# A selective scan's output summed in channel-by-token layout, by identity matmuls instead of transposes, on 8 NeuronCores

## The chip, the cores and the metric

The kernel runs on the 8 cores of one Trainium2 chip. Each core has its own engines: TensorE (PE in the profile, PEld for its weight loads), VectorE (DVE), ScalarE (ACT), GpSimd (POOL) and SyncE (SP, which issues the DMAs here). The metric is the device time of the slowest core in microseconds (us). No core waits for another.

## The reference, cut to what matters

Two layers in float32 on x of shape (4, 1024, 128). The first is a Mamba block: layernorm, RMS norm, in projection to u and z (256 channels each), causal convolution with 4 taps and silu on u, dt from u by a low-rank projection and softplus with limits, b and c by projections and tanh (16 states), then

```python
da = exp(dt[..., None] * a);  db = (dt * u)[..., None] * b[:, :, None, :]
h = da_t * h + db_t                      # for every token, channel and state
y = einsum('bds,bs->bd', h, c_t)         # summed over the 16 states
y = (y + u * d) * silu(z)
y = y @ out_proj_w + out_proj_b
x = x + layernorm(residual + y)          # residual: the normed x
```

The second layer is a mixture of experts: gate logits for 8 experts, the two best weighted by softmax, relu(x @ W1) @ W2 for each expert, the weighted sum, layernorm and residual.

## The kernel before

A core has 512 tokens of one sequence. The scan of a sequence's second half needs the state after its first half, so each core also gets the 512 tokens before its own and reduces them to the state that the scan starts with (the loop with `reach`, lines 584 to 597, 980 to 1005, up to about 72 us). Channels lie on the partitions, in two halves of 128 (`H` = 2).

The own tokens are then scanned in two sub-blocks, `SUB = (384, 128)`. For each sub-block and each of the 16 states there is one step n (`STEPS` = 32, `j, s = divmod(n, states)`):

- POOL makes db = dt u b (L474), ACT makes da = exp(dt a) (L663).
- `scan(n)` on DVE: one scan instruction over both channel halves (L1016).
- `spread_c(n)` on PE: c of this state copied to all partitions by a bf16 matmul with a one-hot matrix (L752), in one of two banks `CB`. It waits for the product of step n-2.
- `times_c(n)` on DVE: the product of the scanned state with c into one of three buffers `hc` (L1026).
- `sum_y(n)` on PE: the product added to the PSUM tensor `Y`. Here it is added transposed: for each tile of 128 tokens and each channel half one PE transpose of 128 x 128, accumulating, so that `Y` holds tokens by channels (6 transposes a step for 384 tokens, 2 for 128). At step 12 (`SKIP_AT`) u times d is added in the same way. All transposes are issued on L674, in the helper `transpose`.

When a sub-block's 16 steps are done, `take_y` on ACT copies `Y` to SBUF (L603), `transpose_y` on PE transposes it back to channels by tokens, and `times_z` on DVE multiplies it with silu(z) from PSUM (L1033). `silu_z` (L974) makes silu(z), doubled, for all 512 tokens in one DVE instruction. `project_out` (L789), `add_x0` (L1039), two layernorms (`stats`, `center`, with `rstd` on POOL), `transpose_x1`, `gate`, the routing arithmetic on DVE and the experts follow: `expert_in` (L819), `relu` (L629, L625), `expert_out` (L831), `mix` (L1109).

Every engine has a fixed program order. The pieces of the rest of sub-block 0 are put among the scan steps of sub-block 1 by the table `WHEN`: each name has a number for j = 0 and one for j = 1. `run(pieces, s, s + 1)` issues, at step s of sub-block 1, the pieces whose number lies in that interval, sorted. Numbers from 16 on come after the last step. On DVE, step n issues `scan(n)`, `times_c(n - 1)` and then the pieces; on PE `spread_c(n)`, the pieces and then `sum_y(n - 1)`. ACT and POOL run some steps ahead (`ACT_LEAD` = 3, `LEAD` = 4). `keep_clock` issues matmuls of zeros whose result nobody reads, 8 and 16 of them in sub-block 1.

`Y` has two PSUM banks. `y_at` puts sub-block 0 in both and sub-block 1 in the second; `CHAIN`, the first bank, takes the results of the small matmuls after the scans.

Of the kernel before, what the change touches and what calls it, by code (L numbers as in the profile page):

```python
# [8 lines left out]
ALU = mybir.AluOpType  # L9
# [4 lines left out]
P = 128  # L14
T = 512
# [44 lines left out]
def mamba_moe(nc, x_before, x_own, first_w, tap_cols, tap_rows, rest_w, w1, w2, out, taps, states, n_exp, inner, d_ff):  # L60
# [31 lines left out]
    with ExitStack() as ctx:  # L92
# [77 lines left out]
        ysb = [trow[:, H * AT[j]:H * AT[j] + SW[j]] for j in range(SUBS)]  # L170
# [21 lines left out]
        y_at = [0, T]  # L192
# [33 lines left out]
        y_taken, yT_done, g_ready, proj_done, r_ready, r_centered, x1_ready, xc_ready, xn1T_done, xn1T_taken = (  # L226
            sem(n) for n in ("y_taken", "yT_done", "g_ready", "proj_done", "r_ready", "r_centered", "x1_ready",
# [77 lines left out]
        def yT_of(j, h):  # L305

            if H * SUB[j] <= T:
                return CHAIN[:, h * SUB[j]:(h + 1) * SUB[j]]
            return [CHAIN, GB][h][:, 0:SUB[j]]
# [17 lines left out]
        def run(pieces, begin, end):  # L327
# [14 lines left out]
            "relu": list(zip((8, 10, 12, 15, 16.3, 16.6, 16.9, 17.2), (17.4 + 0.2 * e for e in range(n_exp)))),  # L342
            "expert_out": list(zip((11, 13.5, 16.1, 16.5, 16.7, 17.1, 17.3, 17.5), (17.7 + 0.2 * e for e in range(n_exp)))),
            "mix": list(zip((12.5, 16.1, 16.3, 16.5, 16.7, 17.1, 17.3, 17.5), (17.7 + 0.2 * e for e in range(n_exp)))),
# [136 lines left out]
        def _(act):  # L481
# [151 lines left out]
            pieces += [(*WHEN["take_y"], take_y), (*WHEN["take_xn1T"], take_xn1T), (*WHEN["exp_logits"], exp_logits)]  # L633
# [36 lines left out]
        def _(pe):  # L670
# [84 lines left out]
            def add_to_y(j, src, begin, end):  # L755

                for t in range(ST[j]):
                    for h in range(H):
                        at = y_at[j] + t * inner + h * P
                        bank_full = (at + P) % T == 0 or (t == ST[j] - 1 and h == H - 1)  # L760
                        last = transpose(Y[:, at:at + P], src(h, t), start=begin and at % T == 0, stop=end and bank_full)
                last.then_inc(ysum_done, 1)

            def sum_y(n):
                j, s = divmod(n, states)
                pe.wait_ge(hc_done, n + 1)
                if s == 0 and j:
                    pe.wait_ge(y_taken, j)
                prod = product(n)
                if s == SKIP_AT:  # L770
                    pe.wait_ge(ud_ready, H)
                    add_to_y(j, lambda h, t: tile(part(half(ud, h), j), t), False, False)
                add_to_y(j, lambda h, t: tile(prod[:, h * SUB[j]:(h + 1) * SUB[j]], t), s == 0, s == states - 1)
# [444 lines left out]
```

## Time and profile before

| | |
|---|---|
| median of 3 runs | 171.39 us (171.08 to 171.65) |
| the profiled execution | 171.73 us, span of its slowest core 169.4 us |
| spans of the eight cores | 167.4 to 169.4 us |
| mean granted TensorE clock of the cores | 0.759 to 0.775 |

The span runs from the first to the last instruction of a core; the rest of the execution's time lies around it. The trace is that of core 7. The granted clock is a share of 2.4 GHz: 0.50 is the 1.2 GHz level.

```profile
PE   5749999972791004017677677895798989999970
DVE  0843633979987899999999999999999895755742
ACT  0053489366899997775647745559206823333320
POOL 4454030159999969999977789100349200110082
```

These lines cut the span in 40 equal slices; a digit is the engine's busy share in tenths. The first 72 us are input, projections and the state before the own tokens. Slices 17 to 26 are the scans of sub-block 0, slices 27 to 33 those of sub-block 1 with the work of sub-block 0 among them, and the rest is the experts.

### The profile page before, as it was taken

To read this page: it belongs to the slowest core of one execution; us is meant where nothing else is said; L and a number is where in the kernel's file an instruction comes from. 1 tells how busy PE (TensorE), PEld (TensorE's weight loads), DVE (VectorE), ACT (ScalarE), POOL (GpSimd) and SP (SyncE) were. 2 spreads that over 40 slices of the span, in tenths; PEclk is the share of its full clock that TensorE was granted. 3 is DMA by queue.
4 is the path that set the end of the run, shared out by engine and by line. 5 is a ranking of instruction groups with operands and counts; after the bars stand their busy time and mean duration, and the time that the engine had idled before them with its cause. 6 is when DMAs were issued, how large, how long until landed. Compare 5 with 4: busy or idle time off the path is not lost.

```text
span 169.1 us, 2624 instructions; the slowest of 8 cores (167.4 to 169.4 us)
## 1 busy us (share of the span) xinstructions
PE 117.7 (70%) x508; PEld 71.5 (42%) x508; DVE 133.6 (79%) x295; ACT 93.5 (55%) x221; POOL 90.8 (54%) x94
## 2 busy tenths in 40 slices
PE   5749999972791004017677677895798989999970
PEld 2224433320220001005456446675356667778970
DVE  0843633979987899999999999999999895755742
ACT  0053489366899997775647745559206823333320
POOL 4454030159999969999977789100349200110082
PEclk9975999998555555555555555569999999999998
DMA  3930004999956950610000000000000000000002
GB/s 108 209 142 0 0 3 62 272 324 283 327 242 139 382 225 0 203 47 0 0 0 0 2 0 0 4 2 0 0 2 2 4 0 2 0 4 0 0 2 62
DMA packets 3849, 12.91 MB, mean 76 GB/s; under 512 B 341, under 2 KB 1877, under 8 KB 2810
## 3 DMA queue, kind: packets, MB, share of 16 engines
q1 hardware_dynamic: 3834, 12.75, 24.8%
q14 instruction: 11, 0.09, 0.2%
q8 instruction: 4, 0.07, 0.2%
HBM read 12.43 MB, written 0.33 MB: 75 GB/s over the span
## 4 chain that ended last, share of the span: by engine, by line
PE 32%; issue 21%; DVE 20%; ACT 18%; DMA 4%; DVEq 1%; ACTq 1%; SPq 1%; POOLq 0%; POOL 0%
PE Y L674 8%; PE G L831 8%; PE HT L819 7%; DVE hs L1016 6%; DVE hc L1026 5%; DMA fw<-first_w 4%; ACT Y L590 4%; PE G L703 3%; ACT G L590 2%; DVE early L948 1%; DVE db L999 1%; ACT CB L590 1%; PE G L743 1%; PE G L692 1%; ACT e_x L509 1%
## 5 line engine op out<-in xcount | busy, mean ns | idle before, releaser
L674 PE MATMUL Y<-fw,hc 128*128 128x128 f32 x128 | 29.4, 379 | 14.1 <-DVE hc L1026 14.0
L674 PEld LDWEIGHTS Y<-fw,hc 128*128 128x128 f32 x128 | 21.9, 199 | 24.6 <-issue 23.9
L474 POOL TENSOR_TENSOR db<-dtu,b_bc 128x768 f32<-128x768 f32 x16 | 29.1, 1852 | 4.3 <-DVE hs L1016 3.9
L455 POOL TENSOR_TENSOR db<-dtu,b_bc 128x1024 f32<-128x1024 f32 x8 | 19.6, 2452 | 3.4 <-DVE dtu L961 1.8
L831 PE MATMUL G<-w_sb,hT 128*128 128x128 f32 x128 | 17.4, 279 | 0.3 <-ACT hT L625 0.3
L819 PE MATMUL HT<-xn1T,w_sb 128*128 128x384 f32 (+1 forms) x64 | 16.9, 386 | 0.0
L831 PEld LDWEIGHTS G<-w_sb,hT 128*128 128x128 f32 x128 | 15.7, 191 | 1.0 <-issue 0.4
L387 POOL TENSOR_SCALAR rs_r<-mv_r 128x3 f32<-128x3 f32 (+1 forms) x2 | 0.6, 282 | 28.8 <-DVE mv_r L863 28.8
L452 POOL TENSOR_TENSOR db<-dtu,b_bc 128x512 f32<-128x512 f32 x8 | 10.2, 1274 | 8.4 <-DMA b_bc<-b_rows 8.4
L629 ACT ACTIVATE hT<-HT 128x384 f32<-128x384 f32 x16 | 7.7, 489 | 11.9 <-PE HT L819 11.9
L1016 DVE TENSOR_TENSOR_SCAN hs<-HT,db 128x770 f32<-128x770 f32 x8 | 14.0, 1754 | 0.0
L1016 DVE TENSOR_TENSOR_SCAN hs<-G,db 128x770 f32<-128x770 f32 x8 | 14.0, 1750 | 0.0
L590 ACT ACTIVATE Y<-early,rw 128x512 f32<-128x512 f32 x16 | 10.4, 681 | 5.1 <-DVE early L948 4.4
L743 PE MATMUL G<-xnT,fw 128*128 128x512 f32 x4 | 4.1, 1132 | 12.6 <-ACT th L536 12.6
L474 POOL TENSOR_TENSOR db_last<-dtu,b_bc 128x256 f32<-128x256 f32 x16 | 12.6, 826 | 0.0
L654 ACT ACTIVATE carry<-hs 128x2 f32<-128x2 f32 x16 | 3.3, 204 | 16.3 <-DVE hs L1016 16.3
L1016 DVE TENSOR_TENSOR_SCAN hs<-early,db_last 128x258 f32<-128x258 f32 x16 | 12.1, 762 | 0.1
L1109 DVE SCALAR_TENSOR_TENSOR acc<-G,comb,acc 128x128 f32<-128x128 f32 x28 | 8.5, 346 | 3.8 <-PE G L831 3.8
L999 DVE SCALAR_TENSOR_TENSOR db<-Y,db 128x512 f32<-128x512 f32 x16 | 10.4, 686 | 0.7 <-ACT Y L590 0.6
L663 ACT ACTIVATE early<-dt,rw 128x128 f32<-128x128 f32 x32 | 10.9, 392 | 0.0
L819 PEld LDWEIGHTS HT<-xn1T,w_sb 128*128 128x128 f32 x64 | 9.7, 191 | 2.6 <-issue 0.2
L1026 DVE TENSOR_TENSOR hc<-hs,CB 128x768 f32<-128x768 f32 (+1 forms) x16 | 10.6, 663 | 0.1
(174 smaller groups left out, 258.6 us busy)
## 6 DMA issues: line engine op xcount, KB each, us to landing
b_bc<-b_rows SPq DMA_DIRECT2D x6, 1024.0 KB, 9.1
b_bc<-b_rows SPq DMA_DIRECT2D x4, 512.0 KB, 6.2
w_sb<-w SPq DMA_DIRECT2D x2, 1024.0 KB, 19.2
rw<-rest_w SPq DMA_DIRECT2D x1, 513.5 KB, 8.6
convk<-tap_cols SPq DMA_DIRECT2D x1, 512.0 KB, 8.1
fw<-first_w SPq DMA_DIRECT2D x1, 327.0 KB, 7.0
xt<-x_before SPq DMA_DIRECT2D x1, 256.0 KB, 3.1
xt<-x_own SPq DMA_DIRECT2D x1, 256.0 KB, 4.2
```

Source lines behind the costliest of these rows:

```text
L452: last = gp.tensor_tensor(half(big(db, s), 0), half(dtu[BEFORE], 0), b_bc[:, s * T:(s + 1) * T], ALU.mult)
L455: last = gp.tensor_tensor(halves(big(db, s)), halves(dtu[BEFORE][:, :]), b_bc[:, s * T:(s + 1) * T].unsqueeze(1).to_broadcast([P, H, T]), ...
L474: gp.tensor_tensor(halves(flat_db(n))[:, :, 1:], of_sub(dtu[OWN], j), part(b_bc[:, s * T:(s + 1) * T], j).unsqueeze(1).to_broadcast([P, H, ...
L590: last = ac.activation(reach(s, h), later[:, h * (T + 1):h * (T + 1) + T], ACT.Exp, scale=rest("a_log", h * states + s, 1))
L663: last = ac.activation(halves(flat_decay(n))[:, h, 1:], part(half(dt, h), j), ACT.Exp, scale=rest("a_log", h * states + s, 1))
L674: return mm(dst, src, first("ident"), start=start, stop=stop, is_transpose=True)
L819: mm(hidden(j, e, k), w1_sb[:, e * d_ff + k * P:e * d_ff + (k + 1) * P], xn1T[j][:, :], start=True, stop=True).then_inc(w1_done, 1)
L831: last = mm(tile(EO[n % 2], t), tile(hT[n % 2][:, k * SUB[j]:(k + 1) * SUB[j]], t), w2_sb[:, (e * FH + k) * P:(e * FH + k + 1) * P], start ...
L999: last = ve.scalar_tensor_tensor(half(big(db, s), h), reach(s, h), 1.0, half(big(db, s), h), ALU.mult, ALU.mult, accum_out=carry[:, s * H ...
L1016: ve.tensor_tensor_scan(flat_hs(n), flat_decay(n), flat_db(n), 0.0, ALU.mult, ALU.add).then_inc(scan_done, 1)
L1026: ve.tensor_tensor(halves(product(n)), halves(flat_hs(n))[:, :, 1:], CB[n % 2][:, 0:SUB[j]].unsqueeze(1).to_broadcast([P, H, SUB[j]]), ALU ...
L1109: last = ve.scalar_tensor_tensor(tile(acc[j], t), y, weight, tile(acc[j], t), ALU.mult, ALU.add)
```

## The change

`sum_y` adds the product to `Y` by a matmul with the identity as the weights and the product as the moving operand, so `Y` holds channels by tokens, the layout of the product: two matmuls of 384 columns a step in sub-block 0, one of 256 in sub-block 1, and as many with u times d at step 12. `take_y` and `transpose_y` go, with their semaphores; `times_z` reads `Y` itself. The sum of sub-block 1's first step now waits for `times_z` of sub-block 0 (`g_ready`), as both use the second bank. `silu_z` moves from step 1 of sub-block 1 to step 3 of sub-block 0. In `WHEN` most numbers get one less.

```diff
-            def take_y(j):
-                act.wait_ge(ysum_done, states * (j + 1) + j + 1)
-                for a in range(0, SW[j], T):
-                    b = min(a + T, SW[j])
-                    last = ac.activation(ysb[j][:, a:b], Y[:, y_at[j] + a:y_at[j] + b], ACT.Copy)
-                last.then_inc(y_taken, 1)
...
+        def y_of(j, h):
+
+            at = h * T if H * SUB[j] > T else T + h * SUB[j]
+            return Y[:, at:at + SUB[j]]
...
-            "take_y": (0, 16.05), "transpose_y": (1, 16.2), "times_z": (2, 16.2), "project_out": (3, 16.4),
-            "add_x0": (4, 16.4), "rstd_r": (4.5, 16.4), "add_x": (6, 16.6), "rstd_y": (6.5, 16.6),
-            "silu_z": (1, LAST + 1), "keep_clock": (5, 6),
-            "transpose_x1": (7, 16.8), "take_xn1T": (7, 16.8), "gate": (9, 17), "rank": (10, 17), "exp_logits": (10, 17.25),
-            "weigh": (11, 17.2),
-            "expert_in": list(zip((8, 10, 12, 15, 16.3, 16.6, 16.9, 17.2), (17.4 + 0.2 * e for e in range(n_exp)))),
...
-            "expert_out": list(zip((11, 13.5, 16.1, 16.5, 16.7, 17.1, 17.3, 17.5), (17.7 + 0.2 * e for e in range(n_exp)))),
-            "mix": list(zip((12.5, 16.1, 16.3, 16.5, 16.7, 17.1, 17.3, 17.5), (17.7 + 0.2 * e for e in range(n_exp)))),
+            "times_z": (1, 16.05), "project_out": (2, 16.2), "add_x0": (3, 16.25), "rstd_r": (3.5, 16.3),
+            "add_x": (5, 16.6), "rstd_y": (5.5, 16.6), "keep_clock": (4, 5),
+            "transpose_x1": (6, 16.8), "take_xn1T": (6, 16.8), "gate": (8, 17), "rank": (9, 17), "exp_logits": (9, 17.25),
+            "weigh": (10, 17.2),
+            "expert_in": list(zip((7, 9, 11, 14, 16.3, 16.6, 16.9, 17.2), (17.4 + 0.2 * e for e in range(n_exp)))),
...
+            "expert_out": list(zip((10, 12.5, 15, 16.5, 16.7, 17.1, 17.3, 17.5), (17.7 + 0.2 * e for e in range(n_exp)))),
+            "mix": list(zip((11.5, 15.1, 16.3, 16.5, 16.7, 17.1, 17.3, 17.5), (17.7 + 0.2 * e for e in range(n_exp)))),
...
             def sum_y(n):
...
                 pe.wait_ge(hc_done, n + 1)
                 if s == 0 and j:
-                    pe.wait_ge(y_taken, j)
+                    pe.wait_ge(g_ready, j)
...
+                if together:
+                    last = mm(Y[:, T:T + H * SUB[j]], first("ident"), prod, start=first_of_sub, stop=last_of_sub)
+                else:
+                    for h in range(H):
+                        last = mm(y_of(j, h), first("ident"), prod[:, h * SUB[j]:(h + 1) * SUB[j]],
+                                  start=first_of_sub, stop=last_of_sub)
...
             def times_z(j):
                 dve.wait_ge(zs2_ready, 1)
+                dve.wait_ge(ysum_done, (states + 1) * (j + 1))
                 for h in range(H):
-                    dve.wait_ge(yT_done, H * (j + 1) if H * SUB[j] <= T else H * j + h + 1)
-                    last = ve.tensor_tensor(g[j][:, h * SUB[j]:(h + 1) * SUB[j]], yT_of(j, h), part(half(zs2, h), j), ALU.mult)
+                    last = ve.tensor_tensor(g[j][:, h * SUB[j]:(h + 1) * SUB[j]], y_of(j, h), part(half(zs2, h), j), ALU.mult)
...
                 if n and n != states:
                     times_c(n - 1)
+                if n == 3:
+                    silu_z()
```

## Rows read from the trace of the kernel before

**Rows 1.** The page, part 1: busy us (share of the span), x instructions.
```profile
PE 117.7 (70%) x508; PEld 71.5 (42%) x508; DVE 133.6 (79%) x295; ACT 93.5 (55%) x221; POOL 90.8 (54%) x94
```

**Rows 2.** Busy time by stretch: us, PE, PEld, DVE, ACT, POOL, granted clock, DMA, GB/s.
```profile
76.90:107.20 30.30, 21.98 (x84) 15.29 (x84) 30.30 (x25) 17.82 (x52) 25.93 (x21) 0.50 0.00 0
...
112.10:128.60 16.50, 12.67 (x80) 8.19 (x80) 15.79 (x42) 7.70 (x33) 4.89 (x8) 0.98 0.00 1
128.60:140.80 12.20, 11.30 (x70) 8.29 (x69) 11.35 (x32) 6.57 (x23) 3.87 (x4) 1.00 0.01 1
140.80:164.60 23.80, 23.41 (x168) 20.35 (x166) 13.69 (x56) 8.78 (x21) 5.12 (x10) 1.00 0.00 1
```

**Rows 3.** Timeline of sub-block 0's scans: start us, us, engine, instruction, x count, [idle before].
```profile
79.22 1.75 DVE L1016 TENSOR_TENSOR_SCAN hs<-G,db 128x770 f32<-128x770 f32 x1
79.45 1.51 PE L674 MATMUL Y<-fw,hc 128*128 128x128 f32 x6 [0.68 <-DVE hc L1026]
80.75 0.53 PE L752 MATMUL CB<-c,onehot 128*128 128x384 bf16 x1
80.89 0.93 DVE L1026 TENSOR_TENSOR hc<-hs,G 128x768 f32<-128x768 f32 x1
81.74 1.75 DVE L1016 TENSOR_TENSOR_SCAN hs<-HT,db 128x770 f32<-128x770 f32 x1
```

**Rows 4.** Groups by form: x count, busy us, mean ns, idle before.
```profile
L674 PE MATMUL Y<-fw,hc 128*128 128x128 f32 x128 | 29.2, 376 | 14.2 <-DVE hc L1026 14.1
L831 PE MATMUL G<-w_sb,hT 128*128 128x128 f32 x128 | 17.4, 279 | 0.3 <-ACT hT L625 0.3
L819 PE MATMUL HT<-xn1T,w_sb 128*128 128x384 f32 x32 | 12.0, 497 | 0.0
L819 PE MATMUL HT<-xn1T,w_sb 128*128 128x128 f32 x32 | 4.9, 275 | 0.0
```

**Rows 5.** Timeline of PE among the experts.
```profile
145.17 1.50 PE L831 MATMUL G<-w_sb,hT 128*128 128x128 f32 x12
146.51 1.46 PE L819 MATMUL HT<-xn1T,w_sb 128*128 128x384 f32 x4
147.80 1.50 PE L831 MATMUL G<-w_sb,hT 128*128 128x128 f32 x12
```

**Rows 6.** PE's timeline, then busy time by stretch, where the clock rises.
```profile
107.23 1.51 PE L674 MATMUL Y<-fw,e_x 128*128 128x128 f32 x6 [0.79 <-DVE hc L1026]
...
110.14 1.49 PE L674 MATMUL Y<-fw,hc 128*128 128x128 f32 x6
...
112.00:113.00 1.00, 0.84 (x6) 0.87 (x7) 0.89 (x3) 1.00 (x6) 0.00 (x0) 0.69 0.02 8
113.00:114.00 1.00, 1.00 (x11) 0.76 (x8) 1.00 (x3) 0.50 (x2) 0.00 (x0) 1.00 0.00 0
```

**Rows 7.** DVE's timeline between the two sub-blocks.
```profile
112.12 0.95 DVE L1026 TENSOR_TENSOR hc<-hs,CB 128x768 f32<-128x768 f32 x1
...
114.50 1.22 DVE L974 SCALAR_TENSOR_TENSOR zs<-th,zf 128x1024 f32<-128x1024 f32 x1
115.63 0.69 DVE L1016 TENSOR_TENSOR_SCAN hs<-early,db_last 128x258 f32<-128x258 f32 x1
116.24 0.39 DVE L1026 TENSOR_TENSOR hc<-hs,CB 128x256 f32<-128x256 f32 x1
116.55 0.55 DVE L1033 TENSOR_TENSOR convk<-Y,zs 128x384 f32<-128x384 f32 x1
...
119.46 0.56 DVE L1039 TENSOR_TENSOR r<-Y,x0b 128x384 f32<-128x384 f32 x1
```

**Rows 8.** PE's timeline: first expert-in, the last sum, after it, the last expert-out.
```profile
128.68 1.53 PE L819 MATMUL HT<-xn1T,w_sb 128*128 128x384 f32 x4
...
141.43 0.60 PE L674 MATMUL Y<-fw,hc 128*128 128x128 f32 x4
...
143.43 1.46 PE L819 MATMUL HT<-xn1T,w_sb 128*128 128x384 f32 x4
149.37 0.30 PE L674 MATMUL Y<-fw,r 128*128 128x128 f32 x1
163.88 0.68 PE L831 MATMUL G<-w_sb,hT 128*128 128x128 f32 x4 [0.28 <-ACT hT L625]
```

**Rows 9.** DVE's timeline: a scan of 258 columns beside POOL's products.
```profile
122.84 1.13 DVE L1016 TENSOR_TENSOR_SCAN hs<-early,db_last 128x258 f32<-128x258 f32 x1
```

More of the change, by code:

```diff
@@ L168, in two @@
             return [sb(f"{name}{j}", per_token * tokens[j]) for j in range(SUBS)]
-        ysb = [trow[:, H * AT[j]:H * AT[j] + SW[j]] for j in range(SUBS)]
         g = [convk[:, H * AT[j]:H * AT[j] + SW[j]] for j in range(SUBS)]
@@ L191, in mamba_moe @@
         XT = [GB, Y[:, 0:T]]
-        y_at = [0, T]
         z_at = [GB[:, :], GB[:, :]]
@@ L225, in mamba_moe @@
             sem(n) for n in ("da_done", "db_done", "scan_done", "carry_saved", "cbc_done", "hc_done", "ysum_done"))
-        y_taken, yT_done, g_ready, proj_done, r_ready, r_centered, x1_ready, xc_ready, xn1T_done, xn1T_taken = (
-            sem(n) for n in ("y_taken", "yT_done", "g_ready", "proj_done", "r_ready", "r_centered", "x1_ready",
+        g_ready, proj_done, r_ready, r_centered, x1_ready, xc_ready, xn1T_done, xn1T_taken = (
+            sem(n) for n in ("g_ready", "proj_done", "r_ready", "r_centered", "x1_ready",
                              "xc_ready", "xn1T_done", "xn1T_taken"))
@@ L753, in spread_c @@
                    start=True, stop=True).then_inc(cbc_done, 1)
[L755 to L762, printed above, removed]
@@ L764, in sum_y @@
             def sum_y(n):
                 j, s = divmod(n, states)
+                first_of_sub, last_of_sub = s == 0, s == states - 1
+                together = H * SUB[j] <= T
                 pe.wait_ge(hc_done, n + 1)
                 if s == 0 and j:
-                    pe.wait_ge(y_taken, j)
-                prod = product(n)
+                    pe.wait_ge(g_ready, j)
                 if s == SKIP_AT:
                     pe.wait_ge(ud_ready, H)
-                    add_to_y(j, lambda h, t: tile(part(half(ud, h), j), t), False, False)
@@ L773, in sum_y @@
-                add_to_y(j, lambda h, t: tile(prod[:, h * SUB[j]:(h + 1) * SUB[j]], t), s == 0, s == states - 1)
-            def transpose_y(j):
-                pe.wait_ge(y_taken, j + 1)
-                pe.wait_ge(z_taken, H)
+                    for h in range(H):
+                        last = mm(y_of(j, h), first("ident"), part(half(ud, h), j), start=False, stop=False)
+                    last.then_inc(ysum_done, 1)
+                prod = product(n)
+                if together:
+                    last = mm(Y[:, T:T + H * SUB[j]], first("ident"), prod, start=first_of_sub, stop=last_of_sub)
+                else:
+                    for h in range(H):
+                        last = mm(y_of(j, h), first("ident"), prod[:, h * SUB[j]:(h + 1) * SUB[j]],
+                                  start=first_of_sub, stop=last_of_sub)
@@ L778, in transpose_y, with project_out @@
+                last.then_inc(ysum_done, 1)
+            def project_out(j):
+                pe.wait_ge(g_ready, j + 1)
                 if j:
                     pe.wait_ge(route, ROUTE * (j - 1) + 1)
-                for h in range(H):
-                    for t in range(ST[j]):
-                        yT = transpose(tile(yT_of(j, h), t), ysb[j][:, t * inner + h * P:t * inner + (h + 1) * P])
-                    yT.then_inc(yT_done, 1)
-            def project_out(j):
-                pe.wait_ge(g_ready, j + 1)
@@ L834, in expert_out @@
                 return of
-            pieces = [(*WHEN["transpose_y"], transpose_y), (*WHEN["project_out"], project_out),
+            pieces = [(*WHEN["project_out"], project_out),
                       (*WHEN["keep_clock"], lambda j: keep_clock(KEEP[j], half(HT, 0))),
```

10 lines of the change are left out of this document (3 added, 7 removed).

## The prediction

> **What bounds the kernel now.** I read the page first. VectorE (DVE) is busy 79% of the span, TensorE (PE) 70%, and the chain of waits is mixed [rows 1]. A mean over stages says little, so next came busy time by stretch [rows 2]. From 76.9 to 107.2 us (the scans of the first 384 tokens, "stage A") DVE is busy all 30.3 us, PE 22.0 at a granted clock of 0.50, the 1.2 GHz level. From 112.1 to 128.6 DVE still has 15.8 of 16.5 us. In 128.6 to 140.8 both are nearly full (PE 11.3, DVE 11.4 of 12.2). From 140.8 to 164.6 PE has 23.4 of 23.8 us at clock 1.00: the experts. So the order is DVE, DVE, both, PE. An edit on the ScalarE (ACT) side is off the path; one that costs DVE before 128 us or PE after it is on it.
>
> The timeline of stage A [rows 3] shows the period: scan 79.22, product with C 80.89, next scan 81.74, so 1.67 + 0.85 = 2.52 us a step and no gap. PE sums a step's product in six transposes, 79.45 to the C spread at 80.75: 1.30 us for 6 x 128 columns, 0.217 each, 2.0 cycles a column at 1.2 GHz. With the spread of C (384 bf16 columns, about 0.32 in the stream) PE needs 1.63 of each 2.52 us.
>
> **The price of an identity matmul.** The change replaces 6 transposes of 128 columns by 2 matmuls of 384. The columns are equal, but not the passes. By form [rows 4], the transposes of L674 have one record a call (16 steps x 6 + 16 x 2 = 128). L819 is called 16 times at 384 columns in the code and has 32 records, and 16 times at 128 with 32; L831 is called 64 times and has 128. An f32 matmul that isn't a transpose is two passes. Their stream [rows 5]: L831 starts at 145.17 and L819 behind it at 146.51, so 12 passes of 128 columns take 1.34 us (0.112 each); the next L831 starts at 147.80, so 4 passes of 384 take 1.29 (0.322 each). That is 2.0 cycles a column and pass at 2.4 GHz (granted clock 1.00 there [rows 2]). So a sum in stage A costs 4 x 0.322 = 1.29 us at the high level (2.57 at the low one) instead of 0.67 (1.30); in the second scans, 256 columns in one matmul, 2 x 0.214 = 0.43 instead of 2 x 0.11 = 0.22. The skip term at step 12 costs the same again.
>
> **Part 1, stage A.** At the low level PE would need 2.57 + 0.32 = 2.89 us of a 2.52 us step: no gap at all. Does the clock stay low? After a stretch without gaps (eighteen transposes and two spreads from 107.23 on) the granted clock went from 0.50 to 0.69 and then 1.00 by 113 us [rows 6]. The new sums are without gaps from 76.9 on, so I expect the rise within the first steps, about 82 us. Until then PE loses 0.37 us a step. The product of step n needs the spread of C that stands behind the sum of n-2; that spread now ends 1.8 us after the product n-2 and will end 3.1 us after it, and is wanted after 2 x 2.52 - 0.93 = 4.1 us. Slack 1.0 us (2.1 with the inserted silu), three to six steps. Cost 0 (bounds 0 and 5, the second if the clock never rises: stalls from step 8 on, 8 x 0.36, and a skip sum of 2.57 less slack). At the high level a step needs 1.45 of 2.52 us, which is cover enough.
>
> The silu of z goes in after step 3: one DVE instruction, 114.50 to 115.63, so 1.13 us [rows 7], on a DVE without gaps. It is not hidden: everything behind it moves by +1.13. It reads two SBUF operands, as the scan at 122.84 does, which took 1.13 instead of 0.69 beside POOL's products [rows 9], and POOL is busy then too; bounds 1.13 and 1.6, I take 1.13.
>
> **Part 2, from the last product of stage A to the experts.** Times here are those of the trace of before; the shift of 1.13 is added at the end. The product of step 15 ends at 113.07 [rows 7]. PE: sum 14 runs 112.13 to 113.42, the spread, sum 15 to 114.77, landed at 114.95. On DVE silu is gone, so it comes to z x y at 114.51 and waits until 115.05: 0.54 idle where it had none. (Before, silu of 1.13 covered the copy of y by ACT and the transposes back; removed with them: 3 ACT copies and 8 transposes, none seen as a DVE wait here.) z x y takes 0.93 as before (116.55 to 117.48) and ends at 116.0. On PE the sum of step 16 now waits for it (new: both use the same banks), 0.43, then a spread, then the out projection, 12 x 0.112 = 1.34, landed at 118.15. DVE has two scans and two products (0.60 and 0.32 each) until 117.83, waits 0.39 and starts the residual add at 118.22. Before: 119.46 [rows 7]. So 1.24 earlier, with one scan step fewer behind it. From there both programs have the same pattern, one step shifted: layernorm, 24 clock-keeping matmuls, x1. The first expert matmul moves from 128.68 [rows 8] to 127.40. With the 1.13 that is 128.53: the experts start where they did, and DVE has one step more to do beside them.
>
> **Part 3, PE from there to the last sum.** Expert-in 4 x 1.29 = 5.16; expert-out 3 x 1.34 = 4.02 (expert 2 is now inside the scans); gate 0.66 (six passes of 0.11); ten sums and the skip term 11 x 0.43 = 4.73; eight spreads 0.5. Together 15.1 us. Gaps: PE waits once for the product of step 26 (0.6, DVE is in the routing arithmetic) and 0.3 at step 28. End 143.3. DVE would be done with the last product at 141.3 and waits about 0.4 for its spread; it no longer sets the pace. Before, the last sum ended at 141.87, and with expert-out 2 and the transposes back PE was at the fifth expert-in at 143.43 [rows 8]. Now the order puts the second out projection ahead of that expert-in, and nothing lies between it and its wait for z x y: landing 0.15, 0.49 of DVE, 0.1 of signalling, so 0.74 idle. Then 0.45 and 1.29: 145.84, where before expert-out 3 started at 145.17: +0.67. Before had 0.35 of small gaps around the transpose at 149.37 [rows 8], of which the earlier chain saves most: +0.32. From there everything is PE order, unchanged: 12 and 4 records alternating, last expert-out at 163.88 [rows 8].
>
> **Sum.** +1.13 (silu) + 0.32 (PE) = +1.45; a schedule made from clean durations misses small stalls, I add 0.15: +1.6. The profiled execution took 171.73 us (span 169.4), so 173.3; the median of the runs shown is 0.34 below it: **173.0 us**, 0.9% slower. Cross-check: PE gets 10 or 11 sums x 0.21 = 2.2 more in its bound stretch, plus 0.7 of wait, less 0.2 of transposes and about 1.1 of old gaps: +1.6.
>
> One rule of the Trainium skill speaks against denser matmuls. The trace shows PE busy 23.4 of 23.8 us at granted clock 1.00 in the expert stretch [rows 2]. The skill, "TensorE: Matmul & The Clock Gate", Part 1, says that once three cores of a die run dense matmuls the die drops to 13/16 of the clock. By that rule, an estimate, the sum would be 7 us more. By the trace it doesn't happen here, and the change adds density only at 80 to 112 us, to 1.45 of 2.52.
>
> **Rivals.**
> (a) The identity sums cost what transposes cost, one pass. Then z x y starts at 114.51, the residual add at 117.4 (0.8 earlier than above), PE isn't full during the scans (2.2 less), the last sum ends 140.9, out projection and fifth expert-in end 143.3, 1.9 before today's 145.17: -1.9 + 1.13 = -0.75 us, **171.39 - 0.75 = 170.6 us**. It decides from one point: whether L674 keeps one record a call. Against it: 64 calls, 128 records of L831.
> (b) The added passes fill today's gaps (PE's 0.9 in 128.6 to 140.8, 0.4 after) and the 0.5 and 0.4 of DVE waits don't come, since ACT's row is freer: +0.2, 171.6. For it: PE's busy time is modelled and may be overstated. Against: the stream rates leave 8% gaps at most.
> (c) The clock stays at the low level through stage A: +5 on top, 178. For it: it did so with 73% busy. Against: [rows 6], and there PE was denser than in the rest of the stage.
> (d) In-order coupling: PE waits for DVE products and DVE for spreads that stand behind expert-out, in turn, four or five times 0.3, with silu slowed by POOL (0.45): +1.5 on top, 174.5.
> (e) The dense stretches get a granted clock of 0.81, all else as forecast: 30 us of PE-bound time become 37, 180. Against: 1.00 throughout.
>
> **How the numbers follow.** Forecast 0.62 (its own range 172.2 to 173.9); (a) 0.07 and a faster order that I don't see 0.04; (b) 0.13; (c) 0.04; (d) 0.08; (e) 0.02. 0.3% (0.5 us) is about what a measurement of this kernel can tell from no change. Faster 0.11, same 0.14, slower 0.75. The range reaches from inside (b) to (d): 171.5 to 174.6.
>
> **What would show it.** L674's transposes gone and the sum's line with 4 records a step in stage A and 2 after; clock 1.00 from about 82 us and DVE without gaps to the end of stage A, about 1.1 us later than now; a DVE wait for PE ahead of z x y and of the residual add; the first expert-in within 0.4 us of 128.6; PE with under 1.2 us of gaps from there to the last sum and a gap of 0.7 ahead of the second out projection. I am wrong if the experts start clearly earlier, or if the sums of the second scans cost 0.22 each.

## The result, and the profile after

| | before | after |
|---|---|---|
| median | 171.41 us (171.08 to 171.65) | 175.68 us (174.6 to 176.02) |
| the profiled execution | 171.73 us, span 169.4 us | 175.72 us, span 174.0 us |
| mean granted clock of the cores | 0.759 to 0.775 | 0.855 to 0.870 |

The ratio is 1.024, interval 1.0192 to 1.0287: 4.3 us slower. The forecast was 173.0 us (1.6 slower), its range ended at 174.6. The direction was right, the size was not.

The page of the changed kernel, part 1, to be held against [rows 1], and of part 2 the granted clock in the 40 slices (9 is 0.9 or more, 5 the 1.2 GHz level):

```profile
PE 120.2 (69%) x468; PEld 66.1 (38%) x468; DVE 134.9 (78%) x295; ACT 92.3 (53%) x218; POOL 91.6 (53%) x94
PEclk9985899998555555555999999999999999999997
```

PE has 2.5 us more of busy time although the clock was higher, DVE 1.3 more. Neither gives 4.3; the places have to be found by stage. Groups by form (records, busy us, mean ns, idle before):

```profile
L762 PE MATMUL Y<-hc,fw 128*128 128x384 f32 x64 | 26.7, 546 | 12.1 <-DVE hc L1009 12.1
L759 PE MATMUL Y<-hc,fw 128*128 128x256 f32 x32 | 9.8, 395 | 2.8 <-DVE hc L1009 1.5 <-DVE convk L1016 1.2
```

32 calls of 384 columns have 64 records, 16 calls of 256 have 32: two passes each, where the transposes of L674 in [rows 4] had one. Busy time by stretch (us, PE, PEld, DVE, ACT, POOL, granted clock, DMA, GB/s), to be held against [rows 2]:

```profile
77.50:84.00 6.50, 6.50 (x12) 3.48 (x13) 6.50 (x6) 3.23 (x9) 6.50 (x4) 0.55 0.00 0
84.00:109.20 25.20, 16.23 (x49) 7.28 (x48) 25.20 (x21) 14.53 (x42) 19.69 (x17) 1.00 0.00 0
...
130.00:146.70 16.70, 16.25 (x92) 11.99 (x90) 13.60 (x36) 8.26 (x28) 4.48 (x5) 1.00 0.00 1
146.70:150.00 3.30, 1.99 (x10) 1.36 (x10) 1.26 (x5) 0.43 (x1) 0.00 (x0) 1.00 0.01 2
150.00:169.20 19.20, 18.89 (x140) 16.78 (x138) 11.56 (x47) 7.04 (x18) 5.10 (x10) 1.00 0.00 1
```

Three things are to be seen here. PE without gaps lifts the clock at about 83 us, and from then on it is 1.00. DVE has no gap in stage A (6.50 of 6.50, 25.20 of 25.20). And between 146.7 and 150 PE, the bound of that part, is busy 1.99 of 3.30 us.

The timeline of the changed kernel's core 7 (start us, us, engine, instruction, x count, [idle before]):

```profile
73.07 1.76 DVE L999 TENSOR_TENSOR_SCAN hs<-HT,db 128x770 f32<-128x770 f32 x1
...
82.28 1.52 DVE L957 SCALAR_TENSOR_TENSOR zs<-th,zf 128x1024 f32<-128x1024 f32 x1
83.72 1.75 DVE L999 TENSOR_TENSOR_SCAN hs<-HT,db 128x770 f32<-128x770 f32 x1
...
113.92 0.94 DVE L1009 TENSOR_TENSOR hc<-hs,CB 128x768 f32<-128x768 f32 x1
114.15 1.53 PE L762 MATMUL Y<-hc,fw 128*128 128x384 f32 x4 [0.49 <-DVE hc L1009]
...
117.18 1.02 DVE L1016 TENSOR_TENSOR convk<-Y,zs 128x384 f32<-128x384 f32 x2 [0.82 <-PE Y L762]
118.35 0.67 PE L759 MATMUL Y<-hc,fw 128*128 128x256 f32 x2 [1.22 <-DVE convk L1016]
118.92 1.56 PE L772 MATMUL Y<-rw,convk 128*128 128x128 f32 x12
120.65 0.56 DVE L1022 TENSOR_TENSOR r<-Y,x0b 128x384 f32<-128x384 f32 x1 [0.61 <-PE Y L772]
...
129.99 1.52 PE L802 MATMUL HT<-xn1T,w_sb 128*128 128x384 f32 x4
...
137.07 1.51 PE L802 MATMUL HT<-xn1T,w_sb 128*128 128x384 f32 x4
138.85 0.67 PE L759 MATMUL Y<-hc,fw 128*128 128x256 f32 x2 [0.27 <-DVE hc L1009]
...
145.81 1.03 PE L759 MATMUL Y<-hc,fw 128*128 128x256 f32 x4
148.15 0.68 PE L772 MATMUL Y<-rw,convk 128*128 128x128 f32 x4 [1.31 <-DVE convk L1016]
149.96 1.50 PE L814 MATMUL G<-w_sb,hT 128*128 128x128 f32 x12
168.49 0.68 PE L814 MATMUL G<-w_sb,hT 128*128 128x128 f32 x4 [0.28 <-ACT hT L614]
```

The first scan of the own tokens starts at 73.07, in the trace of before at 72.53:

```profile
72.53 1.76 DVE L1016 TENSOR_TENSOR_SCAN hs<-HT,db 128x770 f32<-128x770 f32 x1
131.50 0.17 DVE L1061 COPY lg<-Y 128x24 f32<-128x24 f32 x1
132.61 0.17 DVE L1070 TENSOR_TENSOR lex<-lg,lmax 128x24 f32<-128x24 f32 x1
133.62 0.68 DVE L1016 TENSOR_TENSOR_SCAN hs<-early,db_last 128x258 f32<-128x258 f32 x1
```

(The three other rows are used further down.) Nothing ahead of that scan was changed, and it starts anywhere from 69.3 to 73.1 us on the cores and executions seen. So the landmarks of all kernels are **counted from the start of the first scan** (rows keep the time of their trace); counted so, the cores of an execution agree within 0.02 us in after and within 0.1 in most kernels, and small edits can be read from one execution. There are three exceptions: in before, with and without the longer lead tried below, one core (4) is 0.2 ahead of the other seven, as its last product of stage A has no wait of 0.2 for a spread; in the kernel with silu's move alone the cores lie 0.2 apart; and one kernel below has its cores in two groups, which are told apart there. (The profiled execution of one kernel had four cores over 400 us longer than the others; all its rows are from the others.) The last expert-out starts at 163.88 - 72.53 = 91.35 before [rows 8] and at 168.49 - 73.07 = 95.42 after: +4.07. The last sum is done at the start of its row plus four passes of 0.214, 145.81 + 0.86 = 146.67; before, what stood there was done at 143.43 [rows 8]. The step from one landmark to the next:

| step | before | after | forecast difference | measured |
|---|---|---|---|---|
| first scan to the end of the last product of stage A | 40.54 | 41.79 | +1.13 | +1.25 |
| to the residual add | 6.39 | 5.79 | -1.24 | -0.60 |
| to the first expert-in | 9.22 | 9.34 | -0.04 | +0.12 |
| to the last sum done (before: expert-out 2 and the transposes back too) | 14.75 | 16.68 | +1.15 | +1.93 |
| to expert-out 3 (145.17, 149.96) | 1.74 | 3.29 | +0.80 | +1.55 |
| to the last expert-out | 18.71 | 18.53 | -0.35 | -0.18 |
| sum | 91.35 | 95.42 | +1.45 | +4.07 |

The signs are as forecast but for one of 0.1, and the misses all go one way: 0.12 + 0.64 + 0.16 + 0.78 + 0.75 + 0.17 = 2.62.

The time of an execution is not the span of its slowest core, and the difference depends on the kernel: 171.73 - 169.4 = 2.3 us before, 175.72 - 174.0 = 1.7 after. Over all the runs below it is 2.3 to 2.4 on average in the three kernels that sum by transposes alone, 1.7 to 1.8 where both sub-blocks are summed by identity matmuls and 1.5 to 1.6 where only the first is. What makes this difference stays open. For the reader it means that a landmark compared with that of before overstates what the time will show by about 0.6 to 0.8 us, while kernels with the same kind of sums can be compared as they are. For the change that makes 3.5 out of 4.07; the measured 4.3 has an interval of 3.3 to 4.9 and can't tell the two apart.

### The profile page after: what moved, and what is told of

The parts are those of the page before. It is cut to its first block, busy times and chain, and to the rows that moved or that the text cites. A ratio compares the mean times of both kernels' runs of the same rounds, so it can differ in the third digit from the quotient of the medians.

```text
span 174.0 us, 2533 instructions; the slowest of 8 cores (171.6 to 174.0 us)
## 1 busy us (share of the span) xinstructions
PE 120.2 (69%) x468; PEld 66.1 (38%) x468; DVE 134.9 (78%) x295; ACT 92.3 (53%) x218; POOL 91.6 (53%) x94
## 4 chain that ended last, share of the span: by engine, by line
PE 30%; issue 23%; DVE 22%; ACT 15%; DMA 5%; DVEq 1%; SPq 1%; ACTq 1%; POOLq 0%; POOL 0%
PE G L814 8%; DVE hs L999 6%; PE Y L762 6%; PE HT L802 6%; DVE hc L1009 5%; DMA convk<-tap_cols 5%; ACT Y L586 4%; PE G L692 4%; PE Y L759 2%; ACT G L586 2%; DVE early L931 1%; DVE db L982 1%; ACT CB L586 1%; PE Y L772 1%; PE G L732 1%
## 5 line engine op out<-in xcount | busy, mean ns | idle before, releaser
L762 PE MATMUL Y<-hc,fw 128*128 128x384 f32 x64 | 26.7, 546 | 12.1 <-DVE hc L1009 12.1
L470 POOL TENSOR_TENSOR db<-dtu,b_bc 128x768 f32<-128x768 f32 x16 | 30.1, 1904 | 4.8 <-DVE hs L999 4.4
L762 PEld LDWEIGHTS Y<-hc,fw 128*128 128x128 f32 x64 | 12.4, 210 | 24.4 <-issue 20.4
L759 PE MATMUL Y<-hc,fw 128*128 128x256 f32 x32 | 9.8, 395 | 2.8 <-DVE hc L1009 1.5
```

Of the source, the lines that this page charges most:

```text
L470: gp.tensor_tensor(halves(flat_db(n))[:, :, 1:], of_sub(dtu[OWN], j), part(b_bc[:, s * T:(s + 1) * T], j).unsqueeze(1).to_broadcast([P, H, ...
L759: last = mm(Y[:, T:T + H * SUB[j]], first("ident"), prod, start=first_of_sub, stop=last_of_sub)
L762: last = mm(y_of(j, h), first("ident"), prod[:, h * SUB[j]:(h + 1) * SUB[j]], start=first_of_sub, stop=last_of_sub)
```

## The experiments

My theory after the result: three separate prices (silu on a full DVE, the wait for z x y exposed on PE by the place of the second out projection, PE's passes), plus a coupling of DVE and PE by POOL's products. The rival: one cause, PE's added passes, with all else hidden behind them. Ratios are to the kernel before on the same chip, where its median was 171.9, 172.3 and 171.9 us in the three sets of runs.

**Undo silu's move.**

```diff
-                if n == 3:
-                    silu_z()
-            pieces = [(*WHEN["times_z"], times_z), ...
+            pieces = [(1, LAST + 1, lambda j: silu_z()), (*WHEN["times_z"], times_z), ...
```

> The changed kernel with silu of z at its old place, behind the product of step 16, ahead of z x y. The stretch measured is that from the first scan to the last expert-out matmul: 91.35 us before the change, 95.42 after, the same within 0.1 on all cores. Theory A (the loss is a sum of four terms: silu in the scans, waits of VectorE around z x y, second passes of the sums in the second scans, a wait at the second out projection): silu costs 1.44 in the scans (1.13 by its own trace plus 0.31 beside GpSimd's products) and at its old place it covers the 0.82 that VectorE waits for the last sum, so 1.1 is won: 94.3, about 174.4 us in all. Rival B (TensorE alone sets the pace from the experts on, what is won before is lost there): 0.3 or less is won, 95.1.

Measured: 174.23 us, ratio 1.0128 (1.0073 to 1.0183); last expert-out 94.46, 0.97 less than after. DVE's timeline of this kernel, core 0 (silu ahead of it at 112.73):

```profile
114.13 1.02 DVE L1016 TENSOR_TENSOR convk<-Y,zs 128x384 f32<-128x384 f32 x2 [0.17 <-DVE zs L957]
```

At its old place silu fills what is otherwise DVE's wait of 0.82 ahead of z x y. So the move costs about 1 us here, near the 1.1 of theory A.

**The second out projection behind the fifth expert-in.**

```diff
-            "times_z": (1, 16.05), "project_out": (2, 16.2), "add_x0": (3, 16.25), "rstd_r": (3.5, 16.3),
+            "times_z": (1, 16.05), "project_out": (2, 16.35), "add_x0": (3, 16.4), "rstd_r": (3.5, 16.4),
```

> The changed kernel with the second out projection (and its residual add) behind the fifth expert-in instead of ahead of it. Theory A: TensorE's wait of 1.48 us ahead of the out projection is covered by 1.29 us of expert-in, 1.3 to 1.5 won: 94.0, about 174.1 us. Rival C (0.55 of that wait is not the order but a latency at this place that comes again wherever the pieces stand): 0.7 to 0.9 won.

Measured: 173.63 us, 1.0109 (1.0046 to 1.0171); last expert-out 94.21, 1.21 less than after. PE's timeline, core 0, behind the last sum at 143.66:

```profile
144.53 1.45 PE L802 MATMUL HT<-xn1T,w_sb 128*128 128x384 f32 x4
145.91 0.68 PE L772 MATMUL Y<-rw,convk 128*128 128x128 f32 x4
```

The last sum's passes end at 144.52, and the expert-in starts at once where PE had its gap. The gain lies between theory A (1.3 to 1.5) and rival C (0.7 to 0.9). The rival "passes alone" falls with these two: no pass was removed in either, and each gives 1.0 to 1.2 us.

**Sub-block 1 summed by transposes as before, sub-block 0 by identity.**

```diff
-                    last = mm(Y[:, T:T + H * SUB[j]], first("ident"), prod, start=first_of_sub, stop=last_of_sub)
+                    for h in range(H):
+                        last = transpose(Y[:, T + h * P:T + (h + 1) * P], prod[:, h * P:(h + 1) * P],
+                                         start=first_of_sub and h == 0, stop=last_of_sub and h == H - 1)
...
+            def take_y(j):
+                if j:
+                    act.wait_ge(ysum_done, states * (j + 1) + j + 1)
+                    ac.activation(ysb1, Y[:, T:T + SW[1]], ACT.Copy).then_inc(y_taken, 1)
```

In the same edit `transpose_y` returns for this sub-block, and in `WHEN` its `times_z`, `project_out` and `add_x0` go to 16.2, 16.4 and 16.4, so the second out projection is behind the fifth expert-in here too.

> The changed kernel with the second sub-block's sums by transposes again (with the copy, the transposes back and the order of before for its out projection); the first sub-block stays with identity matmuls. Theory A: eleven sums of 0.22 instead of 0.43 beside the experts, 2.3 less for TensorE, of which some 1.5 counts since VectorE is nearly full there too, and the wait ahead of the out projection is covered as it was before, 1.3: 92.6, about 172.8 us. Rival D (VectorE is the bound beside the experts, the second passes were hidden): only the 1.3 is won, 94.1.

Measured: 173.94 us, 1.0109 (1.0057 to 1.0162); last expert-out 93.95, 1.47 less than after. PE's timeline, core 0:

```profile
145.52 0.41 PE L671 MATMUL Y<-fw,trow 128*128 128x128 f32 x2 [0.82 <-ACT trow L601]
```

The passes go, but a wait of 0.82 for ACT's copy appears: the table after had pulled expert-out 2 into the scans, and before that expert covered the copy. Theory A missed by 1.3 us; the number is that of rival D (94.1), but this kernel can't tell whether the passes were hidden, as the new wait of 0.82 lies on top. The next kernels put expert-out 2 back behind and settle it.

**Silu's move alone, in the kernel before.**

```diff
-            pieces = [(*WHEN["silu_z"], lambda j: silu_z()), (*WHEN["times_z"], times_z), ...
+            pieces = [(*WHEN["times_z"], times_z), ...
...
+                if n == 3:
+                    silu_z()
```

> The kernel before with silu of z moved to step 3 of the first scans, nothing else. Theory A: +1.44 in the scans; z x y then waits for the transposes back (0.5 of the 1.13 that silu covered), so 0.6 comes back: 92.2, +0.8 us. Rival B: silu is free in either place (91.4). Rival E: all of it is lost, 92.8.

Measured: 172.65 us, 1.0026 (0.9991 to 1.006), so no difference by the times; by the trace the last expert-out is at 91.96 to 92.14 on the eight cores, +0.6 to +0.8, as theory A had it. DVE's timeline of its slowest core:

```profile
81.43 1.54 DVE L974 SCALAR_TENSOR_TENSOR zs<-th,zf 128x1024 f32<-128x1024 f32 x1
82.89 1.75 DVE L1016 TENSOR_TENSOR_SCAN hs<-HT,db 128x770 f32<-128x770 f32 x1
...
116.95 0.56 DVE L1033 TENSOR_TENSOR convk<-Y,zs 128x384 f32<-128x384 f32 x1 [0.41 <-PE Y L674]
```

1.46 us start to start, and a wait of 0.41 where silu stood. The end of stage A moves by about 1.25, the end of the kernel by half of that or a little more.

**The identity sums alone, in the order of before.** `WHEN` of before, silu at its old place.

```diff
-            "times_z": (1, 16.05), "project_out": (2, 16.2), "add_x0": (3, 16.25), "rstd_r": (3.5, 16.3),
+            "times_z": (2, 16.2), "project_out": (3, 16.4),
+            "add_x0": (4, 16.4), "rstd_r": (4.5, 16.4), "add_x": (6, 16.6), "rstd_y": (6.5, 16.6),
...
-                if n == 3:
-                    silu_z()
```

> The sums by identity matmuls alone: the order table of the kernel before (one step later for everything, second out projection behind the fifth expert-in) and silu of z at its old place. First scan to last expert-out: 91.35 us before, 95.42 with the whole change. Theory A (second passes beside and behind the experts are paid, the order's new waits are what the rest is): last product of the first scans at 40.4, z x y at 43.8 without a wait, experts at 56.0, then ten sums of 0.43 instead of 0.22 of which VectorE's bound hides a part: 93.0, 173.0 us in all. Theory F (the passes are what costs, the order nothing): 94.4. Theory G (the passes are hidden, all the loss is order and silu): 91.3.

Measured: 172.94 us, 1.0081 (1.0034 to 1.0129). On five cores the last expert-out is at 92.98, +1.63. On cores 1, 3 and 7 it is at 93.9 to 94.5. Core 3, PE's timeline and then busy time by stretch:

```profile
116.04 0.67 PE L760 MATMUL Y<-hc,fw 128*128 128x256 f32 x2 [2.37 <-DVE convk L1017]
117.14 2.74 PE L773 MATMUL Y<-rw,convk 128*128 128x128 f32 x12
...
118.00:120.00 2.00, 2.00 (x10) 2.00 (x10) 0.28 (x1) 0.00 (x0) 0.00 (x0) 0.50 0.00 0
```

and core 0 of the same execution:

```profile
114.98 0.67 PE L760 MATMUL Y<-hc,fw 128*128 128x256 f32 x2 [2.36 <-DVE convk L1017]
116.09 1.56 PE L773 MATMUL Y<-rw,convk 128*128 128x128 f32 x12
```

The sum of step 16 has to wait for z x y of sub-block 0, and in the old order that empties PE for 2.4 us. After it the clock fell to the 1.2 GHz level on three of eight cores and the out projection took 2.74 (core 3) instead of 1.56.

The 1.63 is the number of theory A (93.0), but not by its way, so the number is luck. Theory A had the experts start at 56.0; they start at 57.16 (before 56.15). So 1.0 us arises ahead of the experts: the two sums of steps 16 and 17 come behind z x y now and ahead of the out projection, and the residual add is at 47.82 instead of 46.93. From the first expert-in to the last expert-out it is 35.82 against 35.20: only 0.6 us is paid beside and behind the experts in this order.

**After with silu back, the out projection late, and expert-out 2 and mix 1 behind the scans.**

```diff
-            "expert_out": list(zip((10, 12.5, 15, 16.5, 16.7, 17.1, 17.3, 17.5), (17.7 + 0.2 * e for e in range(n_exp)))),
-            "mix": list(zip((11.5, 15.1, 16.3, 16.5, 16.7, 17.1, 17.3, 17.5), (17.7 + 0.2 * e for e in range(n_exp)))),
+            "expert_out": list(zip((10, 12.5, 16.1, 16.5, 16.7, 17.1, 17.3, 17.5), (17.7 + 0.2 * e for e in range(n_exp)))),
+            "mix": list(zip((11.5, 16.1, 16.3, 16.5, 16.7, 17.1, 17.3, 17.5), (17.7 + 0.2 * e for e in range(n_exp)))),
```

> Identity sums in both sub-blocks with the changed kernel's order, but silu of z at its old place, the second out projection behind the fifth expert-in, and expert-out 2 and the mix of expert 1 behind the last scan as before. Theory A: the gains of the two single moves add (0.97 and 1.21 from 95.42), and expert-out 2 behind the scans lets VectorE finish earlier but leaves TensorE's total alone: 93.0 to 93.2. Theory H (expert-out 2 inside the scans is itself a cost, since products wait for spreads that stand behind it): 92.4 or less.

Measured: 173.21 us, 1.0051 (1.0014 to 1.0089); last expert-out 93.60, 1.82 less than after, where the two edits alone gave 0.97 + 1.21 = 2.18. It misses both theories: A by 0.4, H by 1.2. PE's timeline, core 0:

```profile
141.15 1.50 PE L814 MATMUL G<-w_sb,hT 128*128 128x128 f32 x12
143.78 0.61 PE L772 MATMUL Y<-rw,convk 128*128 128x128 f32 x4
```

The last sum ends at about 141.1; between it and the second out projection PE has no gap, and the last expert-out is still 2.25 later than before. How much of that is the passes, the next kernel says.

**Mixed:** the sums of the third experiment, silu at its old place, expert-out 2 and mix 1 as just shown. Then the same with silu made by GpSimd.

> The first sub-block by identity matmuls (TensorE has room in those scans), the second by transposes as before, silu of z at its old place, the order one step earlier, expert-out 2 and the mix of expert 1 behind the last scan. Theory A: z x y at 43.2, residual add at 46.4 (46.9 before), first expert-in at 55.6 (56.15 before), and no added passes beside the experts, one scan step more there: 90.9 to 91.3, about 171.1 us, at or just under the kernel before. Theory B (TensorE's total decides): the same 0.5 earlier at the end, 90.8. Theory F: 91.35 or more if the extra scan step beside the experts costs what the earlier start wins.

```diff
+                if n == 18:
+                    pool.wait_ge(z_taken, H)
+                    gp.tensor_scalar(zs2[:, :], th_z[:, :], 1.0, 1.0, ALU.add, ALU.mult).then_inc(zs2_half, 1)
+                    pool.wait_ge(zs2_half, 1)
+                    gp.tensor_tensor(zs2[:, :], zs2[:, :], zf[:, :], ALU.mult).then_inc(zs2_ready, 1)
```

> As the run before it, with silu of z made by GpSimd in two instructions while it is ahead of the scans, none on VectorE. Theory A: VectorE then waits for the last sum ahead of z x y until 42.7 (0.8), so 0.5 is won and not 1.13: first expert-in at 55.1, end 90.4, about 170.6 us. Theory I (GpSimd's two instructions delay products that VectorE needs): nothing won.

Measured: 172.42 us, 0.9991 (0.9956 to 1.0027), last expert-out 92.72; with silu on GpSimd 172.12 us, 0.9985 (0.9958 to 1.0012), 92.49. Neither differs from before by the times, though both are later by the trace (+1.37 and +1.14, of which about 0.8 is the part that the times don't show, as said above). The forecasts of theory A, 90.9 to 91.3 and 90.4, were both missed.

The mixed kernel differs from the one ahead of it by the sums of sub-block 1 alone (with their copy and transposes back, behind expert-out 2). Its last expert-out is 93.60 - 92.72 = 0.88 earlier: so much do the identity sums of sub-block 1 cost in this order. The other 1.37 over before remains with transposes there, so it isn't the passes of sub-block 1 but what is left of the change: the identity sums of sub-block 0 and the order one step earlier. The mixed kernel, core 0, DVE's timeline:

```profile
141.68 0.42 DVE L1030 TENSOR_TENSOR hc<-hs,CB 128x256 f32<-128x256 f32 x1 [0.90 <-PE CB L749]
```

The experts start 0.53 earlier than in before (first expert-in 55.62 against 56.15), but the last product ends at 70.20 against 68.30. Two small things are in the way: DVE's routing step lies beside POOL's products (131.45 to 132.26 for one instruction of 24 columns), and the last product waits 0.90 for a spread of C that stands behind expert-in 3. With silu on GpSimd z x y starts at 42.67, as forecast, and the residual add 0.48 earlier, but the experts only 0.17. The next kernels take the two things away.

**Expert-in 3 and relu 3 one step later, in after.**

```diff
-            "expert_in": list(zip((7, 9, 11, 14, 16.3, 16.6, 16.9, 17.2), (17.4 + 0.2 * e for e in range(n_exp)))),
+            "expert_in": list(zip((7, 9, 11, 15, 16.3, 16.6, 16.9, 17.2), (17.4 + 0.2 * e for e in range(n_exp)))),
```

> The changed kernel with expert-in 3 and its relu behind the last spread of C (15) instead of ahead of it (14). Now the last product waits 0.63 us for that spread, and 0.90 in the mixed kernel. Theory A (coupling by order is one of the missing terms): the wait goes, last product 0.6 earlier, but TensorE's total is the same, so the end moves by 0.0 to 0.3: 95.2. Theory B (that wait is on the path): 0.6, 94.8.

Measured: 175.51 us, 1.0221 (1.0187 to 1.0255); last expert-out 95.33. The last product ends 0.72 earlier (71.38 against 72.10), the last sum when it did (73.77). In after PE sets the end of the scans, not this wait of DVE (theory A).

**POOL 16 steps ahead, in after and in before.** All products of sub-block 1 are then made ahead of the two `rstd` pieces. In both kernels:

```diff
-    LEAD = 4
+    LEAD = 16
```

> The changed kernel with all of GpSimd's products made ahead of its layernorm pieces (it idles some 14 us ahead of the first of them now), so none runs beside VectorE's short scans and the routing. Theory A (part of the miss is that the routing arithmetic, one step earlier, now meets these products: 2.63 us against 2.12): the scan at 124.0 falls from 1.06 to 0.60 and the experts start 0.45 earlier; beside the experts VectorE wins 1.2 more, which TensorE, nearly full, lets through in part: 94.6 to 95.0. Theory J (products beside scans are harmless): 95.4.

> The kernel before with GpSimd's products ahead of its layernorm pieces, nothing else. Theory A: experts 0.45 earlier, VectorE's stretch beside them 0.8 to 1.2 shorter, and there TensorE has 0.9 to 1.3 us of waits for VectorE to give back: 90.0 to 90.5 instead of 91.35, about 170.4 us. Theory J: 91.3.

Measured: after 174.93 us, 1.0174 (1.012 to 1.0227), last expert-out 94.45, 0.97 less; before 170.59 us, 0.9945 (0.9912 to 0.9979), last expert-out 90.27, 1.08 less. The changed kernel with this edit, core 0, DVE's and PE's timeline:

```profile
131.28 0.18 DVE L1053 TENSOR_TENSOR lex<-lg,lmax 128x24 f32<-128x24 f32 x1
...
122.72 3.62 PE L669 MATMUL HT<-zeros 128*128 128x512 bf16 x16
126.66 0.50 PE L663 MATMUL Y<-fw,r 128*128 128x128 f32 x3
127.89 1.53 PE L802 MATMUL HT<-xn1T,w_sb 128*128 128x384 f32 x4 [0.24 <-ACT xn1T L597]
142.74 1.03 PE L759 MATMUL Y<-hc,fw 128*128 128x256 f32 x4
```

The small instruction of the routing step is back at 0.18. First expert-in to last sum takes 14.85 us here and took 129.99 to 145.81 = 15.82 in after. The start of the experts did not move (56.9 in both), where theory A had 0.45. DVE is earlier there: it has the input of `transpose_x1` ready at 125.73. But PE comes to it only at 126.66, behind the 16 clock-keeping matmuls that start at 122.72 and a sum. In before the same edit brings the experts 0.35 earlier (55.81). So 94.45 is a little better than theory A's 94.6 to 95.0, and all of the gain comes beside the experts.

**All of it:** mixed, silu on GpSimd, expert-in 3 a step later, 16 steps of lead.

> The mixed kernel (first sub-block by identity, second by transposes, silu of z on GpSimd) with expert-in 3 behind the last spread and GpSimd's products ahead of its layernorm pieces. From its 92.5: 0.45 before the experts, 0.9 for the spread, about 1.2 of VectorE beside the experts. Theory A: 90.0 to 90.6, as fast as or faster than any, about 170.1 us. Theory K (one more scan step beside the experts eats what the earlier start wins): 90.9 to 91.4.

Measured: 170.24 us, 0.9916 (0.9888 to 0.9943); last expert-out 90.43, 0.92 before that of before. The last product (138.16, core 0) no longer waits for a spread. This kernel beats before and after; so does before with nothing but the lead. The two intervals overlap and the trace has the second 0.16 ahead, so that the mixed sums add anything isn't shown. The mixed order starts the experts 0.90 earlier than before with the lead (54.91 against 55.81) and ends no earlier: the step more beside the experts eats it, as theory K had it. In before the lead alone gains 1.08; in the mixed kernel it was changed together with expert-in 3, and their shares of the 2.06 (92.49 to 90.43) weren't separated.

## Why the prediction was wrong

Three terms of the sum were mis-sized, all to the favourable side: the earlier chain of Part 2 was to gain 1.24 us and gained 0.60, the stretch of PE beside the experts was to last 15.9 and lasted 16.68, and the gap ahead of the second out projection was to be 0.74 and was about 1.5. Most of the reason is common to them: hand-overs between engines and durations beside GpSimd were taken from the cleanest rows.

**What held.** The identity sums cost two passes each, as the records above show. The clock rose at about 83 us where about 82 was forecast: 0.55 over 77.5 to 84 and 1.00 from 84 on. DVE has no gap in stage A, and the end of stage A is 1.25 later (forecast 1.13), so silu is not hidden. The new DVE waits ahead of z x y and of the residual add are there (0.82 and 0.61), and PE's order at the end is unchanged. So the rivals (a), (b), (c) and (e) are out. On (e): the granted clock stays at 1.00 from 84 to 169.2 us. The rule weighed for it, the Trainium skill, "TensorE: Matmul & The Clock Gate", Part 1, a drop to 13/16 under dense matmuls on three cores of a die, is not what this trace shows; with it the granted clock would read 0.81.

**Silu, Part 1: the price at the low bound.** The term was 1.13, from an instruction with POOL idle [rows 7]. Measured 1.44 (82.28 to 83.72), 1.46 in before. The forecast had a bound of 1.6, with [rows 9] as the nearest row beside POOL, and took the other end. It cost only +0.12 at the end of stage A, as a wait of 0.2 for a spread went, the one that core 4 of before lacks too.

**Part 2: hand-overs between engines.** From the start of product 15 to z x y I had 115.05 - 112.12 = 2.93 and it was 117.18 - 113.92 = 3.26; from there to the add 3.17 against 3.47. The first of the last two sums starts 0.23 after the product starts, where I let both start together. Then z x y ends at about 118.10 and the sum starts at 118.35; the out projection's stream ends at about 120.3 and the add starts at 120.65. I had taken 0.1 for the first and less than 0.3 for the second. The gain was 0.60 instead of 1.24. A chain that hops four times between DVE and PE pays 0.2 to 0.35 each time.

**Part 3, the length of PE's stretch.** Forecast 15.9 from first expert-in to last sum (127.40 to 143.3; its terms, 15.1 of stream and waits of 0.6 and 0.3, add up to 16.0), measured 16.68. The run with 16 steps of lead says how much is what: its stretch is 15.7 long (14.85 to the start of the last sum, 0.86 for its passes) with less than 0.2 of waits in it, so the stream itself is about 15.5, 0.4 over my term. First expert-in to the sum behind it is 1.36 in both kernels (here 129.99 to 131.35), where I had 1.29, and seven such pieces of the experts lie in the stretch. The rest is rival (d): the waits came to 16.68 - 15.5 = 1.2 instead of 0.9. From expert-in 2 to the sum behind it it is 1.78 (137.07 to 138.85), as the product comes late from behind the routing step; in the run with the lead 1.34. (d) named the mechanism and had its size at +1.5, which was too much: these waits add 0.3 and the slower silu 0.3. The lead takes 1.0 us out of after and 1.1 out of before, so most of it was there already.

How it comes: the routing step. In DVE's timeline of the changed kernel:

```profile
132.73 0.18 DVE L1044 COPY lg<-Y 128x24 f32<-128x24 f32 x1
133.82 0.70 DVE L1053 TENSOR_TENSOR lex<-lg,lmax 128x24 f32<-128x24 f32 x1
135.36 0.69 DVE L999 TENSOR_TENSOR_SCAN hs<-early,db_last 128x258 f32<-128x258 f32 x1
```

and POOL's of core 7:

```profile
129.05 5.42 POOL L470 TENSOR_TENSOR db_last<-dtu,b_bc 128x256 f32<-128x256 f32 x6
```

POOL's products run to 134.47. A step earlier in the scans the routing arithmetic falls among them: 132.73 to 135.36 is 2.63 us, in before 131.50 to 133.62 is 2.12, with 0.17 for the instruction that now takes 0.70. The Trainium skill, "SBUF — State Buffer", section "SBUF: two separate sides", says that an instruction of DVE with two operands in SBUF and one of GpSimd that reads SBUF lock each other out of a shared port pair rather than share it. The trace agrees: the copy of as many columns from PSUM keeps its 0.18.

**Part 3, the gap ahead of the second out projection.** This was the largest miss at one place: 0.74 forecast, 1.31 by the profile, near 1.5 from the end of the sum's four passes (145.81 + 0.86 = 146.67) to 148.15. The chain of waits there (start us, us, engine, by "issue" time in which nothing seen was waited for):

```profile
146.90 0.41 issue
147.31 0.50 DVE convk L1016 x2
147.81 0.33 issue
```

I had 0.15 and 0.1 for the two hand-overs. They took 0.41 and 0.33. The second is in line with the 0.2 to 0.35 of Part 2. The first stays open: it is 0.4 to 0.5 wherever the last two sums run back to back, and 0.11 in the kernel where expert-out 2 and expert-in 4 follow the last sum and a wait of 0.26 lies ahead of it; nothing that I ran separates the two. And that the gap was in the order at all was a choice of the change, and moving one piece takes it away (1.21 us). The forecast had that gap as given and priced it at 0.74.

**The sum.** Undone alone, silu's move gives back 0.97 and the place of the out projection 1.21. The experiments also cut the +4.07 into parts that add up. From 95.42 to 93.60, 1.82: silu's move, the out projection's place and expert-out 2 inside the scans. From 93.60 to 92.72, 0.88: identity sums in sub-block 1. From 92.72 to 91.35, 1.37: what is left of the change, the identity sums of sub-block 0 and the order one step earlier, which puts one scan step more beside the experts and the routing beside POOL's products. A run with the old order and identity sums in sub-block 0 alone, which would split this last part, was not made. The cross-check of the forecast reached its +1.6 with 2.2 for the passes less about 1.1 of old gaps. The work of 2.2 is there, but where one order was run with both kinds of sums it costs 0.88; and of the old gaps about half went (PE idle 0.90 in 128.6 to 140.8 before [rows 2], 0.45 in 130.0 to 146.7 after). That it came out at the same +1.6 is no support for it.

## What to carry to other kernels

An f32 matmul with an identity is twice the passes of a transpose of the same columns. Where PE sets the pace it costs: 0.88 us here. Where PE has spare time, in the first scans, it delayed nothing, but no run shows that it gains either: the mixed kernel has its residual add 0.57 earlier (46.36 against 46.93) and ends no earlier than before. When a table of times is shifted by a step, read what each piece stood behind before: it was the cover of a wait (silu for the copy, expert-out 2 for the transposes back), and the shift exposes it. In a forecast of an in-order chain, take the hand-over between engines, and the duration beside a busy GpSimd, from rows in which they occur, not from the cleanest row: six small misses in one direction made 1.6 us into 4.3.

## What the hardware showed that I had not expected

- The same wait of PE, 2.37 and 2.36 us, brought the clock down to 0.50 on three cores and left it at 1.00 on the other five of one execution. It cost 0.9 to 1.5 us on those cores (93.9 to 94.5 against 92.98). As the slowest core counts, an order with such a wait is a risk even if most cores don't show it. What set the three cores apart isn't shown.
- A DVE instruction of 24 columns took 0.70 instead of 0.17 beside GpSimd's products, as long as a scan of 258. Having GpSimd finish earlier gave 1.0 and 1.1 us in two kernels, and only kernels with it beat the kernel before. One DVE instruction of 1024 columns (1.13 alone, 1.44 beside GpSimd) became two on GpSimd (1.05 and 2.35 us in the mixed kernel), where they cost DVE nothing.
- The clock-keeping matmuls can stand in the way: with 16 steps of lead in after, PE reached `transpose_x1` 0.9 us after its input was ready, behind them and a sum.
- With a mean clock of 0.86 instead of 0.77 the kernel was slower. The clock rose because PE had more to do where DVE was the bound, and a higher clock there buys nothing.
